# Additive attention layers: the empty nodes' products on 32 rows each, the mean in every row

## Chip, cores, metric

The kernel runs on one core of one Trainium2 chip. The metric is the device time of one execution in microseconds (us), the median of several runs. Engines: PE is TensorE (matrix products; PEld its weight loads), DVE is VectorE, ACT is ScalarE, POOL is GpSimd, SP issues DMAs.

## The reference, cut to what matters

Four graph layers run one after the other on x (16 batches, 1024 nodes, 64 features) with one adjacency matrix; after each, x becomes the layer norm of x plus the layer's result. The first and the third layer are additive attention and share all code that the change touches:

```python
Wh = einsum('bni,io->bno', h, W)
s1, s2 = Wh @ a[:64, 0], Wh @ a[64:, 0]
e = leaky_relu(s1[:, :, None] + s2[:, None, :], 0.2)
e = e + where(adj == 0, -1e9, 0)            # third layer: where(adj > 0, e, -9e15)
attention = softmax(e, axis=2)
h_prime = einsum('bnm,bmo->bno', attention, Wh)
x = layernorm(x + elu(h_prime))
```

A node with no neighbour at all (an empty node) has the same masked score everywhere, so its softmax is uniform and its row of h_prime is the mean of Wh over all 1024 nodes. The kernel adds that case separately.

## The kernel before, in words

The nodes lie in 8 tiles of 128 on the partitions. The opening reads the adjacency, turns it on PE into `keep.mask` (neighbours on partitions) and sums its columns into the degrees. From them `find_empty` (line 419) writes `keep.empty`, 128 rows by 1024 nodes: in the rows that `row_used` names, 0 and 32, it has a one for each empty node, elsewhere zeros. The second layer reads `keep.empty` too (L2015, all 128 rows, its own totals standing in rows 0 and 32).

`additive_layers` (line 480) computes one batch per step, 16 steps in the first and 16 in the third layer; n counts batches over both layers. Each engine has its own written-out order (`gpsimd`, `vector`, `scalar`, `tensor`), tied by semaphores. On PE one step is (line 852):

- `project(n+1)`: `sum_up` (L794) multiplies the sum of x over the nodes (`x_sum`, one column, 128 rows) with the weights and leaves 64 totals in row 0 of `ps_x`; then the projection of all nodes (L803, 8 instructions) and the wide score rows (L809, 2 instructions).
- `multiply_empty(n)` (L832): 16 instructions, each `keep.empty` (128 rows, 64 nodes, loaded as weights) times `mean_row` (128 rows, 65 columns); they start the sums in `ps_out`, one for each of 8 node tiles and 2 column halves. In `mean_row` only row 0 is not zero: 64 means and a one.
- `multiply(n, s, t)` (L845) for the 8 tiles t: 16 instructions each, weights that DVE made (L612) times the values, summed onto the same `ps_out`. Between the tiles stand the small steps for batch n+1: `turn_top` (L816) after tile 0, `turn_x` (L786) after tile 1, `spread_tops` (L821) after tile 2.

DVE makes the weights of a batch (L612, eight times) and between them divides the batch before (L619, L622), reduces the top of the next batch per partition (`find_tile_top`, L589) and, after tile 2's weights, over the partitions out of PSUM (`find_minus_top`, L594, which waits for L816); then come ELU (L628), the copy of the tops (L604) and the norm. ACT copies the projection out of PSUM (`copy_hidden`, L705), right behind it the totals, divided by the node count, into row 0 of `mean_row` (`copy_mean`, L699), and then does exponentials, the factors of the next batch and the norm's squares and writes (L165, L185). `multiply_empty` waits for `copy_mean` and for the divide of the batch before; `mean_row` has two buffers. A product in 32-bit floats is issued as two passes, so each PE instruction here shows as two loads and two products in the trace.

Two lines of the fourth layer serve for comparison. `make_heads` (L1432) has four instructions of 64 rows by 64 columns in a row: row half g and output half g write the first PSUM bank, row half g and the other output half the second; all four lie on different quarters of the array. `multiply_heads` (L1517) uses all 128 rows and alternates between the two column halves.

Of the kernel before, what the change touches and what calls it, by code (L numbers as in the profile page):

```python
# [5 lines left out]
F32 = mybir.dt.float32  # L6
# [3 lines left out]
ACT = mybir.ActivationFunctionType  # L10
AX = mybir.AxisListType

BATCH, NODES, DIM = 16, 1024, 64
P = 128
# [312 lines left out]
def opening(nc, mem, ins, keep, additive, weights):  # L327
# [49 lines left out]
    def gpsimd():  # L377
        pool.memset(keep.ident[:, :], 0.0).then_inc(consts, 1)
        pool.memset(keep.minus_half[:, :], -0.5).then_inc(consts, 1)
        pool.memset(keep.ones_r[:, :].bitcast(F32), 1.0).then_inc(consts, 1)  # L380
        pool.memset(keep.ones[:, :], 1.0).then_inc(consts, 1)
        pool.memset(keep.minus_sum[:, :].bitcast(F32), 0.0).then_inc(consts, 1)
        pool.memset(row_used[:, :], 0.0).then_inc(consts, 1)
        pool.wait_ge(consts, 6)
        for row in (0, LOW):
            pool.memset(row_used[row:row + 1, :], 1.0).then_inc(consts, 1)
        pool.wait_ge(consts, 8)
        for h in range(HALVES):
            pool.memset(keep.minus_sum[h * DIM:(h + 1) * DIM, h * DIM:h * DIM + 1].bitcast(F32), -1.0)\
                .then_inc(consts, 1)  # L390
        pool.wait_ge(consts, 10)
        pool.affine_select(out=keep.ident[:, :], in_=keep.ident[:, :], compare_op=ALU.not_equal, fill=1.0,
                           base=0, pattern=[[-1, P]], channel_multiplier=1).then_inc(consts, 1)
        additive.clear()
        pool.memset(keep.bias_rows[:, :, :], 0.0).then_inc(keep.bias_cleared, 1)
        pool.wait_ge(keep.bias_cleared, 1)
        additive.scale_values(0, 0)
# [19 lines left out]
        dve.wait_ge(copied, TILES - 1)  # L417

    def find_empty():
        dve.wait_ge(consts, 11)  # L420
        dve.wait_ge(degree_ready, 1)
        dve.tensor_scalar(keep.empty[:, :], degree[:, :], 0.0, row_used[:, 0:1], ALU.is_equal, ALU.mult)\
           .then_inc(empty_ready, 1)
# [15 lines left out]
        additive.copy_x(1)  # L439

    def tensor():
        pe.wait_ge(consts, 11)
        for i in range(TILES):
            pe.wait_ge(masked, i + 1)
            if i >= 2:
# [34 lines left out]
def additive_layers(nc, mem, keep):  # L480
# [75 lines left out]

    def clear():
        for s in range(2):
            pool.memset(mean_row[s][:, :], 0.0).then_inc(empty_tile, 1)
        pool.wait_ge(empty_tile, 2)  # L560
        for s in range(2):
            pool.memset(mean_row[s][0:1, DIM:AUG], 1.0).then_inc(empty_tile, 1)
        pool.wait_ge(empty_tile, 4)

    def gpsimd(first, beside):
        for b in range(BATCH):
# [127 lines left out]
    def copy_mean(b):  # L694

        act.wait_ge(total_full, b + 1)
        act.wait_ge(empty_tile, 4)
        wait(act, weights_used, TILES * (b - 1))
        act.activation(mean_row[b % 2][0:1, 0:DIM], ps_x[0:1, total_cols], ACT.Copy, scale=1.0 / NODES)\  # L699
           .then_inc(mean_row_ready, 1)  # L700

    def copy_hidden(b):
# [88 lines left out]
    def sum_up(b):  # L791

        wait(pe, mean_row_ready, b)
        pe.matmul(ps_x[0:1, total_cols], x_sum[b % 2][:, :], keep.w_aug[b // BATCH][:, 0:DIM], start=True, stop=True)\  # L794
          .then_inc(total_full, 1)

    def project(b):
# [26 lines left out]
    def multiply_empty(b):  # L824
# [1 line left out]
        pe.wait_ge(mean_row_ready, b + 1)  # L826
        wait(pe, mixed_ready, 2 * b)
        stage.wait_out(b)
        for i in range(TILES):
            for c in range(COLS):  # L830
                at = i * P + c * SIDE
                pe.matmul(ps_out[c * SIDE:(c + 1) * SIDE, i * WIDE:i * WIDE + AUG],  # L832
                          keep.empty[:, at:at + SIDE].bitcast(F32), mean_row[b % 2][:, :],
                          start=(i % PER_BANK == 0), stop=False, skip_group_check=True)

    def multiply(b, s, t):

# [1614 lines left out]
```

## Time and profile before

| what | us |
|---|---|
| median of 3 runs | 2029.12 (2028.95 to 2029.56) |
| the profiled execution, its own time | 2027.78 |
| its span, first to last instruction | 2025.5 |
| PE busy | 1912.5 (94%) |
| DVE busy | 1624.3 (80%) |
| ACT busy | 1246.0 (62%) |
| granted TensorE clock, mean | 0.978 |

The first additive layer lies at about 45 to 250 us of the span, the second layer after it to about 474, the second use of the additive code (third layer) at 474 to 693, the fourth layer behind. Times in rows are microseconds from the span's start; an engine is busy while it executes an instruction, and PE products are pipelined, so the length of one product is longer than the distance to the next. The granted clock is a share of 2.4 GHz: 1.00 is the upper of two levels, 0.50 (1.2 GHz) the lower.

### The profile page before, as it was taken

Reading aid. Unit: us, or ns where it says so; the run is one execution under the profiler, and the core shown is the slowest. Engines: PE = TensorE matmul, PEld = TensorE weight load, DVE = VectorE, ACT = ScalarE, POOL = GpSimd, SP = SyncE. Lnnn points to the kernel's source line nnn. Section 1 sums busy time; section 2 is a strip of 40 time slices with the busy share of each in tenths; the row PEclk is TensorE's granted clock in tenths of the full one; section 3 lists DMA queues with packets and bytes.
Section 4 is the critical chain, followed back from the end, with each engine's and each line's share of the span. In section 5 each row is a group of like instructions: output and inputs, shape, how many; then the busy total and the mean of one; then the engine's idle time right before and its main releaser. Section 6 shows DMA issues by size and latency. Waiting matters only on the chain.

```text
span 2025.5 us, 51832 instructions
## 1 busy us (share of the span) xinstructions
PE 1912.5 (94%) x22356; PEld 1190.5 (59%) x22356; DVE 1624.3 (80%) x1914; ACT 1246.0 (62%) x2296; POOL 589.6 (29%) x443
## 2 busy tenths in 40 slices
PE   6999878999999799999999999999999999999983
PEld 4888766777888544555545545545455455454542
DVE  2999967887999887788888788888887888888863
ACT  2677766654877676566565665665656656656552
POOL 0233347873333300123122121231221212312215
PEclk7999989998999999999999999999999999999996
DMA  6000000000000001010110100101101001011010
GB/s 173 4 4 3 3 1 1 1 1 2 3 4 3 3 12 32 13 28 12 38 27 12 39 22 18 28 12 38 28 12 39 22 17 28 12 38 27 12 45 15
DMA packets 50363, 42.19 MB, mean 21 GB/s; under 512 B 33112, under 2 KB 36760, under 8 KB 50136
## 3 DMA queue, kind: packets, MB, share of 16 engines
q1 hardware_dynamic: 47752, 38.33, 6.9%
q8 instruction: 176, 2.88, 0.6%
q10 hardware_dynamic: 2384, 0.56, 0.2%
q14 instruction: 51, 0.42, 0.1%
HBM read 25.76 MB, written 4.72 MB: 15 GB/s over the span
## 4 chain that ended last, share of the span: by engine, by line
PE 58%; DVE 4%; POOL 1%; issue 1%; ACT 0%; DMA 0%; SPq 0%; ACTq 0%
PE fourth_ps_out L1517 22%; PE fourth_ps_scores L1467 7%; PE fourth_ps_out L1532 6%; PE fourth_ps_scores L1470 5%; PE fourth_ps_scores L1473 5%; DVE fourth_weights L1178 3%; PE fourth_ps_scores L1491 2%; PE fourth_ps_prep L1432 2%; PE fourth_ps_prep L1442 2%; PE fourth_ps_scores L1494 1%; PE fourth_ps_scores L1500 1%; PE fourth_ps_scores L1497 1%; PE fourth_ps_prep L1424 1%; DVE fourth_cat L1157 1%; PE fourth_ps_prep L1401 1%
## 5 line engine op out<-in xcount | busy, mean ns | idle before, releaser
L1178 DVE TENSOR_TENSOR fourth_weights<-fourth_weights,keep_mask 128x1024 f32<-128x1024 f32 x512 | 666.0, 1342 | 108.9 <-ACT fourth_weights L1336 107.1
L1336 ACT ACTIVATE fourth_weights<-fourth_ps_scores 128x1024 f32<-128x1024 f32 x512 | 497.0, 1024 | 347.4 <-PE fourth_ps_scores L1473 326.0
L1517 PE MATMUL fourth_ps_out<-fourth_weights,fourth_x_stage 128*64 128x512 f32 x2048 | 498.2, 605 | 4.9 <-DVE fourth_weights L1178 4.9
L612 DVE SCALAR_TENSOR_TENSOR additive_weights<-additive_ps_row,additive_gain,keep_mask 128x1024 f32<-128x1024 f32 x256 | 319.2, 1267 | 4.2 <-ACT additive_ps_row L727 4.2
L845 PE MATMUL additive_ps_out<-additive_values,additive_weights 128*64 128x65 f32 x8192 | 282.6, 225 | 27.0 <-DVE additive_weights L612 23.7
L845 PEld LDWEIGHTS additive_ps_out<-additive_values,additive_weights 128*64 128x64 f32 x8192 | 257.8, 139 | 49.4 <-DVE additive_weights L612 37.0
L1517 PEld LDWEIGHTS fourth_ps_out<-fourth_weights,fourth_x_stage 128*64 128x64 f32 x2048 | 124.2, 136 | 251.6 <-issue 216.3
L1467 PE MATMUL fourth_ps_scores<-fourth_g_high,fourth_x_high 64*128 64x512 f32 x1024 | 229.5, 445 | 2.1 <-ACT fourth_weights L1336 2.1
L1467 PEld LDWEIGHTS fourth_ps_scores<-fourth_g_high,fourth_x_high 64*128 64x128 f32 x1024 | 95.9, 183 | 200.7 <-issue 102.2
L1470 PE MATMUL fourth_ps_scores<-fourth_g_high,fourth_x_low 64*128 64x512 f32 x1024 | 202.1, 391 | 0.0
L1473 PE MATMUL fourth_ps_scores<-fourth_g_low,fourth_x_high 64*128 64x512 f32 x1024 | 201.5, 389 | 0.0
L1343 ACT ACTIVATE fourth_weights<-fourth_ps_scores 128x1024 f32<-128x1024 f32 x128 | 125.5, 1026 | 113.0 <-PE fourth_ps_scores L1500 112.6
L1185 DVE TENSOR_TENSOR fourth_weights<-fourth_weights,keep_mask 128x1024 f32<-128x1024 f32 x128 | 153.2, 1237 | 43.1 <-ACT fourth_weights L1343 43.1
L1068 POOL TENSOR_TENSOR fourth_biased<-fourth_mixed,keep_rows_in 128x512 f32<-128x512 f32 x16 | 33.3, 2080 | 439.2 <-DVE fourth_mixed L1193 439.2
L1532 PEld LDWEIGHTS fourth_ps_out<-fourth_h_values,fourth_weights 128*64 128x64 f32 x4096 | 124.6, 138 | 30.0 <-issue 29.0
L1532 PE MATMUL fourth_ps_out<-fourth_h_values,fourth_weights 128*64 128x65 f32 x4096 | 133.3, 223 | 0.9 <-DVE fourth_weights L1185 0.9
L1473 PEld LDWEIGHTS fourth_ps_scores<-fourth_g_low,fourth_x_high 64*128 64x128 f32 x1024 | 96.4, 184 | 22.8
L1470 PEld LDWEIGHTS fourth_ps_scores<-fourth_g_high,fourth_x_low 64*128 64x128 f32 x1024 | 96.5, 185 | 11.1
L176 POOL TENSOR_TENSOR additive_norm_rstd<-additive_norm_variances,keep_minus_half 128x8 f32<-128x8 f32 x32 | 53.4, 1670 | 167.0 <-DVE additive_norm_variances L170 167.0
L185 ACT ACTIVATE keep_x<-additive_norm_y,additive_norm_offset,additive_norm_rstd 128x64 f32<-128x64 f32 x256 | 88.1, 429 | 7.7 <-POOL additive_norm_offset L179 7.7
L165 ACT ACTIVATE additive_norm_squares<-additive_norm_y,additive_norm_minus_mean 128x64 f32<-128x64 f32 x256 | 85.1, 340 | 3.5 <-DVE additive_norm_minus_mean L159 3.5
L545 POOL TENSOR_TENSOR additive_values<-additive_hidden,additive_values 128x512 f32<-128x512 f32 x32 | 33.8, 1057 | 171.2 <-ACT additive_values L724 171.2
(210 smaller groups left out, 2790.5 us busy)
## 6 DMA issues: line engine op xcount, KB each, us to landing
fourth_recip_wide<-recip_out SPq DMA_DIRECT2D x128, 128.0 KB, 2.9
opening_adj<-in_adj SPq DMA_DIRECT2D x8, 512.0 KB, 8.0
fourth_h_high<-fourth_h_high SPq DMA_DIRECT2D x32, 128.0 KB, 2.7
fourth_h_low<-fourth_h_low SPq DMA_DIRECT2D x32, 128.0 KB, 2.4
out<-keep_x SPq DMA_DIRECT2D x16, 256.0 KB, 2.6
dens_out<-fourth_mixture SPq DMA_DIRECT2D x64, 4.0 KB
keep_x<-in_x ACTq DMA_DIRECT2D x1, 512.0 KB, 18.5
fourth_dens<-dens_out SPq DMA_DIRECT2D x32, 8.0 KB, 1.6
```

The lines of the kernel that those rows point to most:

```text
L185: act.activation(x[:, t, :], self.y[n % 2][:, t, :], ACT.Identity, bias=self.offset[:, t:t + 1], scale=self.rstd[:, t:t + 1]).then_inc(x_w ...
L612: dve.scalar_tensor_tensor(out=weights[t % RING][:, :], in0=ps_row[s][:, :], scalar=gain[s][:, t:t + 1], in1=keep.mask[:, t, :].bitcast(F3 ...
L845: last = pe.matmul(ps_out[part, i * WIDE:i * WIDE + AUG], weights[t % RING][:, i * P + c * SIDE:i * P + (c + 1) * SIDE], values[s][:, t, 0 ...
L1178: dve.tensor_tensor(buf, buf, keep.mask[:, st.t, cols(half)].bitcast(F32).unsqueeze(1) .to_broadcast([P, 2, HALF]), ALU.mult).then_inc(wei ...
L1185: dve.tensor_tensor(buf[:, :], buf[:, :], keep.mask[:, 2 * p + u, :].bitcast(F32), ALU.mult)\
L1336: act.activation(weights[st.slot + half][:, :], ps_scores[half][:, :], ACT.Exp)\
L1343: act.activation(weights[slot + u][:, :], ps_scores[u][:, :], ACT.Exp).then_inc(exp_ready, 2)
L1467: pe.matmul(ps_scores[half][:, cols(g)], x_high[s][rows(g), nodes], g_high[pair][rows(g), cols(half)], start=True, stop=False)
L1470: pe.matmul(ps_scores[half][:, cols(g)], x_low[s][rows(g), nodes], g_high[pair][rows(g), cols(half)], start=False, stop=False)
L1473: last = pe.matmul(ps_scores[half][:, cols(g)], x_high[s][rows(g), nodes], g_low[pair][rows(g), cols(half)], start=False, stop=True)
L1517: last = pe.matmul(ps_out[rows(g), cols(half)], x_stage[st.s][:, st.t, g, :], weights[st.slot + half][:, cols(g)], start=(st.t == 0), stop ...
L1532: last = pe.matmul(ps_out[c * SIDE:(c + 1) * SIDE, i * WIDE:i * WIDE + AUG], weights[slot + u][:, i * P + c * SIDE:i * P + (c + 1) * SIDE] ...
```

## The change

`row_used` now has ones in rows 0, 32, 64 and 96, so `keep.empty` holds the same line in four rows. `sum_up` loads `x_sum` repeated into 128 columns, so that the totals come out in all 128 rows of `ps_x`, and `copy_mean` copies all 128 rows. `mean_row` is set to ones beforehand in place of zeros. `multiply_empty` takes 32 rows of `keep.empty` and `mean_row` for each instruction, a different quarter for each of four in a row: quarters 0 and 1 for the two column halves of a tile of the first PSUM bank, quarters 2 and 3 for those of a tile of the second bank. The tiles come in the order 0, 4, 1, 5, 2, 6, 3, 7 in place of 0 to 7.

```diff
-        for row in (0, LOW):
+        for row in range(0, P, LOW):
             pool.memset(row_used[row:row + 1, :], 1.0).then_inc(consts, 1)
...
     def clear():
         for s in range(2):
-            pool.memset(mean_row[s][:, :], 0.0).then_inc(empty_tile, 1)
+            pool.memset(mean_row[s][:, :], 1.0).then_inc(empty_tile, 1)
         pool.wait_ge(empty_tile, 2)
-        for s in range(2):
-            pool.memset(mean_row[s][0:1, DIM:AUG], 1.0).then_inc(empty_tile, 1)
-        pool.wait_ge(empty_tile, 4)
...
-        act.activation(mean_row[b % 2][0:1, 0:DIM], ps_x[0:1, total_cols], ACT.Copy, scale=1.0 / NODES)\
+        act.activation(mean_row[b % 2][:, 0:DIM], ps_x[:, total_cols], ACT.Copy, scale=1.0 / NODES)\
            .then_inc(mean_row_ready, 1)
...
-        pe.matmul(ps_x[0:1, total_cols], x_sum[b % 2][:, :], keep.w_aug[b // BATCH][:, 0:DIM], start=True, stop=True)\
+        pe.matmul(ps_x[:, total_cols], x_sum[b % 2][:, :].to_broadcast([P, P]), keep.w_aug[b // BATCH][:, 0:DIM], start=True, stop=True)\
           .then_inc(total_full, 1)
...
-        for i in range(TILES):
-            for c in range(COLS):
-                at = i * P + c * SIDE
-                pe.matmul(ps_out[c * SIDE:(c + 1) * SIDE, i * WIDE:i * WIDE + AUG],
-                          keep.empty[:, at:at + SIDE].bitcast(F32), mean_row[b % 2][:, :],
-                          start=(i % PER_BANK == 0), stop=False, skip_group_check=True)
+        for k in range(PER_BANK):
+            for h in range(HALVES):
+                for c in range(COLS):
+
+                    i, quarter = h * PER_BANK + k, (COLS * h + c) * LOW
+                    at = i * P + c * SIDE
+                    pe.matmul(ps_out[c * SIDE:(c + 1) * SIDE, i * WIDE:i * WIDE + AUG],
+                              keep.empty[quarter:quarter + LOW, at:at + SIDE].bitcast(F32),
+                              mean_row[b % 2][quarter:quarter + LOW, :],
+                              start=(k == 0), stop=False, skip_group_check=True)
```

The rest of the diff counts the semaphores of the constants (11 becomes 13, `empty_tile` 4 becomes 2). On PE, the rows of a batch from the last tiles of the batch before to tile 1 stood so (out<-in by name, then rows and columns of what is written, then how many instructions):

```order
27 L845 MATMUL additive_ps_out<-additive_values,additive_weights 64x65 x80
28 L794 MATMUL additive_ps_x<-keep_w_aug,additive_x_sum 1x64
29 L803 MATMUL additive_ps_x<-keep_w_aug,additive_x_turned 128x65 x8
30 L809 MATMUL additive_ps_row<-additive_x_turned,keep_w_wide 128x512 x2
31 L832 MATMUL additive_ps_out<-additive_mean_row,keep_empty 64x65 x16
32 L845 MATMUL additive_ps_out<-additive_values,additive_weights 64x65 x16
33 L816 MATMUL additive_ps_x<-keep_ident,additive_tile_top 1x128
```

and stand now, at the same place:

```order
27 L846 MATMUL additive_ps_out<-additive_values,additive_weights 64x65 x80
28 L791 MATMUL additive_ps_x<-keep_w_aug,additive_x_sum 128x64
29 L800 MATMUL additive_ps_x<-keep_w_aug,additive_x_turned 128x65 x8
30 L806 MATMUL additive_ps_row<-additive_x_turned,keep_w_wide 128x512 x2
31 L832 MATMUL additive_ps_out<-additive_mean_row,keep_empty 64x65 x16
32 L846 MATMUL additive_ps_out<-additive_values,additive_weights 64x65 x16
33 L813 MATMUL additive_ps_x<-keep_ident,additive_tile_top 1x128
```

No step has moved; the sum writes 128 rows in place of one, and the 16 instructions of the empty nodes keep their number and the size of what they write.

## Rows read from the trace of the kernel before

**Rows 1.** The page's first part: busy us (share of the span), instructions.
```profile
PE 1912.5 (94%) x22356; PEld 1190.5 (59%) x22356; DVE 1624.3 (80%) x1914; ACT 1246.0 (62%) x2296; POOL 589.6 (29%) x443
```

**Rows 2.** Stretches: length; busy PE, PEld, DVE, ACT, POOL; granted clock; DMA, GB/s.
```profile
62.00:200.00 138.00, 132.34 (x3290) 113.38 (x3286) 125.91 (x187) 100.88 (x347) 43.72 (x45) 1.00 0.01 4
545.00:660.00 115.00, 109.96 (x2748) 94.44 (x2748) 105.80 (x156) 87.54 (x298) 37.23 (x36) 1.00 0.01 3
```

**Rows 3.** Waits of DVE at 30 to 760 us: total, times, longest.
```profile
DVE additive_top_pair L594 <- PE additive_ps_x L816: 31.8, 30, 3.0
```

**Rows 4.** Timeline, weight loads (PEld) in one batch: start, length, [idle before <-releaser].
```profile
111.00 1.01 PEld L845 LDWEIGHTS additive_ps_out<-additive_values,additive_weights 128*64 128x64 f32 x32 [0.25 <-DVE additive_weights L612]
...
112.08 0.09 PEld L794 LDWEIGHTS additive_ps_x<-keep_w_aug,additive_x_sum 128*1 128x1 f32 x2
112.28 0.97 PEld L803 LDWEIGHTS additive_ps_x<-keep_w_aug,additive_x_turned 64*128 64x128 f32 x16
...
114.24 1.01 PEld L832 LDWEIGHTS additive_ps_out<-additive_mean_row,keep_empty 128*64 128x64 f32 x32 [0.76 <-ACT additive_mean_row L699]
...
115.16 1.02 PEld L845 LDWEIGHTS additive_ps_out<-additive_values,additive_weights 128*64 128x64 f32 x32
...
116.25 0.09 PEld L816 LDWEIGHTS additive_ps_x<-keep_ident,additive_tile_top 128*1 128x1 f32 x2
116.56 1.01 PEld L845 LDWEIGHTS additive_ps_out<-additive_values,additive_weights 128*64 128x64 f32 x32 [0.22 <-issue]
```

**Rows 5.** Timeline, PEld around the spreading of the tops, a batch earlier.
```profile
105.96 0.29 PEld L821 LDWEIGHTS additive_ps_x<-additive_top_pair,keep_ones 1*128 1x128 f32 x2
106.27 2.88 PEld L845 LDWEIGHTS additive_ps_out<-additive_values,additive_weights 128*64 128x64 f32 x96
```

**Rows 6.** Timeline, DVE and ACT in the same two batches.
```profile
103.31 0.28 DVE L594 TENSOR_REDUCE additive_top_pair<-additive_ps_x 1x1 f32<-1x128 f32 x1 [1.00 <-PE additive_ps_x L816]
...
113.94 0.20 ACT L699 ACTIVATE additive_mean_row<-additive_ps_x 1x64 f32<-1x64 f32 x1
116.67 0.28 DVE L594 TENSOR_REDUCE additive_top_pair<-additive_ps_x 1x1 f32<-1x128 f32 x1 [1.01 <-PE additive_ps_x L816]
```

**Rows 7.** Timeline, PE in the fourth layer: eight products each of two lines.
```profile
917.18 1.09 PE L1432 MATMUL fourth_ps_prep<-fourth_mixture,keep_post 64*64 64x512 f32 x8
...
949.69 1.89 PE L1517 MATMUL fourth_ps_out<-fourth_weights,fourth_x_stage 128*64 128x512 f32 x8
```

**Rows 8.** ACT by line, 60 to 260 and 245 to 455 us: busy, mean ns | idle.
```profile
L185 ACT ACTIVATE keep_x<-additive_norm_y,additive_norm_offset,additive_norm_rstd 128x64 f32<-128x64 f32 x112 | 38.5, 429 | 2.4 <-POOL additive_norm_offset L179 2.4
L722 ACT ACTIVATE additive_gain<-additive_below 128x8 f32<-128x8 f32 x14 | 2.8, 200 | 0.0
L699 ACT ACTIVATE additive_mean_row<-additive_ps_x 1x64 f32<-1x64 f32 x14 | 2.7, 196 | 0.0
...
L1916 ACT ACTIVATE second_turned<-second_ps_out 128x512 f32<-128x512 f32 x29 | 16.8, 578 | 1.0 <-PE second_ps_out L2015 1.0
L1922 ACT ACTIVATE second_logs<-second_ps_back 128x256 f32<-128x256 f32 x29 | 10.7, 369 | 0.3 <-PE second_ps_back L2022 0.2
```

**Rows 9.** The odd batches: timeline, and the clock of one stretch.
```profile
50.67 0.28 DVE L594 TENSOR_REDUCE additive_top_pair<-additive_ps_x 1x1 f32<-1x128 f32 x1 [1.09 <-PE additive_ps_x L816]
246.84 1.15 PE L832 MATMUL additive_ps_out<-additive_mean_row,keep_empty 128*64 128x65 f32 x32 [1.13 <-DVE additive_mixed L622]
...
474.40:478.00 3.60, 3.52 (x64) 3.56 (x64) 1.12 (x1) 0.00 (x0) 1.52 (x2) 0.50 0.02 5
474.44 1.84 PEld L832 LDWEIGHTS additive_ps_out<-additive_mean_row,keep_empty 128*64 128x64 f32 x32 [2.71 <-issue]
476.13 1.89 PEld L845 LDWEIGHTS additive_ps_out<-additive_values,additive_weights 128*64 128x64 f32 x32
478.52 0.28 DVE L594 TENSOR_REDUCE additive_top_pair<-additive_ps_x 1x1 f32<-1x128 f32 x1 [2.99 <-PE additive_ps_x L816]
491.23 0.28 DVE L594 TENSOR_REDUCE additive_top_pair<-additive_ps_x 1x1 f32<-1x128 f32 x1
```

More of the change, by code:

```diff
@@ L384, in gpsimd @@
         pool.wait_ge(consts, 6)
-        for row in (0, LOW):
+        for row in range(0, P, LOW):
             pool.memset(row_used[row:row + 1, :], 1.0).then_inc(consts, 1)
-        pool.wait_ge(consts, 8)
+        pool.wait_ge(consts, 10)
         for h in range(HALVES):
@@ L390, in gpsimd @@
                 .then_inc(consts, 1)
-        pool.wait_ge(consts, 10)
+        pool.wait_ge(consts, 12)
         pool.affine_select(out=keep.ident[:, :], in_=keep.ident[:, :], compare_op=ALU.not_equal, fill=1.0,
@@ L419, in find_empty @@
     def find_empty():
-        dve.wait_ge(consts, 11)
+        dve.wait_ge(consts, 13)
         dve.wait_ge(degree_ready, 1)
@@ L441, in tensor @@
     def tensor():
-        pe.wait_ge(consts, 11)
+        pe.wait_ge(consts, 13)
         for i in range(TILES):
@@ L696, in copy_mean @@
         act.wait_ge(total_full, b + 1)
-        act.wait_ge(empty_tile, 4)
+        act.wait_ge(empty_tile, 2)
         wait(act, weights_used, TILES * (b - 1))
-        act.activation(mean_row[b % 2][0:1, 0:DIM], ps_x[0:1, total_cols], ACT.Copy, scale=1.0 / NODES)\
+        act.activation(mean_row[b % 2][:, 0:DIM], ps_x[:, total_cols], ACT.Copy, scale=1.0 / NODES)\
            .then_inc(mean_row_ready, 1)
```

## The prediction

> **What bounds the kernel now.** I read the page's first part, then the stretches of the two additive layers, then what the engines wait for there, then one batch in order of time. Over the whole span PE is busy 94% and DVE 80% [rows 1], a mean over four layers with different limits. In the additive stretches DVE is busy 91 to 92% and PE 96%, at a granted clock of 1.00 [rows 2], so each is nearly full and the question is who waits for whom. DVE has one large wait there: the reduction that takes the maximum out of PSUM (L594) waits for PE's turning product (L816), 30 times, 31.8 us together [rows 3]. One of these belongs to the opening and one to the second layer; 28 lie in additive batches.
>
> The order of time shows the loop. A batch lasts 13.36 us: L594 starts at 103.31 and 116.67 [rows 6]. From L594 on DVE works nearly without a gap up to the weights of tile 7, which release PE at 111.00. From there the path lies on PE: the 16 instructions of tile 7, the sum (L794, 112.08), the projection (L803, 112.28), the wide rows (L809), the empty nodes (L832, 114.24), tile 0 (L845, 115.16), the turning product (L816, 116.25) [rows 4]. DVE meanwhile does its 4.7 us and then stands 1.01 us until 116.67 [rows 6]. So in such a batch each nanosecond added to or taken from PE between 111.00 and 116.6 changes the batch by as much, as long as DVE still waits: at most 1.0 us a batch.
>
> **The change, part by part.** *The sum (L794)* now loads 128 columns, x_sum repeated, in place of one. All durations come from neighbours. L794 starts and the next line's loads follow 0.20 us later; L816, also with one-column loads but 128 moving columns, takes 0.31 [rows 4]. The difference, two products with 64 columns more, is 0.11, so 64 columns cost 0.055 and what is left, 0.09, is the gap that PE leaves before the loads of a line with another shape. L821 has 128-column loads and only two moving columns, and also takes 0.31 [rows 5]: less the gap, 0.11 for each of its two loads, one after the other. The new sum: two loads 0.22, the last product 0.055, the gap 0.09, together 0.365, so **+0.16 us**. Bounds: 0 if the loads go beside tile 7's products, +0.22 if nothing overlaps. I take 0.16, since L821's row is the same load and shows it uncovered.
>
> *The empty nodes' products (L832)*: 16 instructions, two passes each, hence 32 loads and products, 0.92 us until the next line's loads [rows 4]. That is 16 steps of 0.058, and 65 columns of one product cost 0.056 by the number above: two products go side by side, one for each column half. With four row quarters, four consecutive products sit on different parts of the array. The nearest row is L1432, on two row halves and two column halves: its eight products of 512 columns take 1.09 us, where L1517's eight, on column halves alone, take 1.89 [rows 7]. The difference, 0.80, is two products' time (512 columns, 8 x 0.055 = 0.44 each): L1432 runs four abreast in two steps, L1517 two abreast in four. So I cost the new stage at 8 steps of 0.058, its first loads 0.055, and a gap of 0.09 before tile 0, which it did not need before, since L832 and L845 had one shape: 0.62 in place of 0.92, **-0.30 us**. Bounds: -0.30, and +0.15 if only two go abreast (16 steps again, plus gap and loads). I take four abreast, by the row with the same kind of placement.
>
> L1432 also lets row halves 0 and 1 write one PSUM bank at once, on different column halves, as quarters 0 and 1 do here [rows 7]. The Trainium skill speaks against that: "TensorEngine Tiling (Array Packing)", section Restrictions and Gotchas, says that different row tiles cannot access the same PSUM bank at the same time. By that rule quarters 0 and 1 take turns, two go abreast, and the sum is that of the slower rival below; by the row it is the -0.30.
>
> *The copy of the mean (L699)* goes from 1 to 128 rows of 64 columns, and it must end before L832 starts. It takes 0.196 [rows 8]. From 128x512 at 0.578 and 128x256 at 0.369 [rows 8] a 128x64 copy out of PSUM extrapolates to 0.21; L185, 128x64 but with two operands from memory, takes 0.429 [rows 8]. I take 0.20, since L722, 128 rows with a constant factor, needs 0.200 [rows 8]. It ends at 114.14 now and L832's loads start at 114.24, as soon as L809's products and the gap are over; both ends move by the same 0.16, so it stays covered, by some 0.04. If it cost 0.43, that cover is gone and L832 starts 0.19 later.
>
> *Constants*: two one-element memsets more and two fewer on POOL, at 2.5 us, while the loads of the adjacency run: 0. *Who waits for the sum*: the projection, ACT's copy of it (L705), and behind that DVE's L589 all come up to 0.16 later; what DVE loses there comes off its wait at L594, which stands behind it, so 0.
>
> *Sum.* A regular batch: 0.16 - 0.30 = **-0.14 us**; DVE's wait falls from 1.00 to 0.86. Of the 28 waiting batches two are the first of their layer. Layer one's first batch (L594 at 50.67, wait 1.09) has its sum long before, covered by the opening: -0.30. Layer three's first batch runs L832 at a granted clock of 0.50 (1.2 GHz) in 1.69 us [rows 9]; halved steps save about 0.6, but the clock comes up near 478, and what arrives earlier runs longer at the low level: -0.3 to -0.6, taken as -0.45. Two more of the third layer, the one at 491.23 [rows 9] and another like it, show no wait; they may give 0.1 together. The last batch of a layer has no L594; there L832 waits for DVE (1.13 us [rows 9]) and DVE paces what follows: 0. Total: 26 x 0.14 + 0.30 + 0.45 + 0.1 = **4.5 us**. The profiled execution, 2027.78 us, would take 2023.3. Its own time is 1.3 us under the median of the three runs, 2029.12; against that median I predict **2024.6 us**.
>
> **The rivals.** *1. The sum's wide loads cost nothing*, as they go beside tile 7's products: -0.30 in 26 batches, 26 x 0.16 = 4.2 us more, 2020.4 us. For it: within L832 and L845 a step of 0.058 has room for no load beside its products, so loads do run beside products. Against: a gap already stands before L794, whose one-column loads start only after tile 7's products.
> *2. The copy of the mean becomes what L832 waits for.* At a price halfway to L185's 0.429 or at all of it [rows 8], L832 starts 0.08 to 0.19 later and eats most of the 0.14 or more than all. With 0.85 left from the odd batches: 2027.0 to 2029.5, nearly no change. Against: L722's row.
> *3. The quarters go only two abreast* (slower). Place: L832. 16 steps of 0.058 plus gap and uncovered loads is +0.15, with the sum +0.31 in 28 batches, +9 us: 2038 us. It decides as soon as a step of four costs more than 0.078 (0.14 / 7 above 0.058). For it: no row here has products of 32 rows. Against: L1432's row. The rule of the Trainium skill's tiling page, quoted above, would bring about this case.
>
> **How the numbers follow.** Forecast 0.64, rival 1 0.08, rival 2 0.18, rival 3 0.10. The forecast's own range, with steps of 0.058 to 0.066, and the sum at +0.12 to +0.22, has batches of -0.18 to -0.02, so 2023.4 to 2027.7, and with the 0.6 us by which the three runs differ below it, from 2022.8. The range asked for holds the forecast and rival 2 and leaves out rivals 1 and 3: 2022.4 to 2029.5, with 0.4 more at the low end for the odd batches. About 0.2%, 4.1 us, is what a measurement of this kernel can tell from no change, and the forecast lies just beyond that line (2025.0). Two thirds of the forecast and rival 1 give faster: 0.50. The rest of the forecast and rival 2 give no change: 0.39. Rival 3 and a trace of rival 2 give slower: 0.11.
>
> **What would show it.** In the profile after: L832's loads to tile 0's loads in 0.6 us with 32 products still (right), 1.0 or more (rival 3). The sum to the projection in 0.36 (right) or 0.20 (rival 1). The copy of the mean near 0.2 us and PE not waiting for it past the gap (right), or L832 starting only behind it (rival 2). DVE's wait at L594 at 0.86, the batch at 13.22 us. The forecast is wrong if L594 waits as long as before, or if the clock in the additive stretches falls below 1.00.

## The result and the profile after

| | us | runs |
|---|---|---|
| before, beside it | 2029.34 (2024.57 to 2030.54) | 6 |
| after | 2020.25 (2018.79 to 2025.6) | 6 |
| ratio | 0.9964, 95% 0.9948 to 0.9981 | |
| profiled execution of after | 2025.6, span 2023.3, clock 0.976 | 1 |

The change is faster by 0.36%, and 2020.25 lies below the range I gave (2022.4 to 2029.5). The execution of after that was profiled (last row) is the slowest of the six and only 2.2 us faster than the profiled execution of before (2027.78). So the two traces, taken whole, explain neither the 0.36% nor my miss; they must be read stage by stage, beside further executions. First the stage that the prediction is about. The timeline of one batch of after, first on PE and its loads, then ACT and DVE (start, length, [idle before <-releaser]):

```profile
111.22 0.30 PEld L791 LDWEIGHTS additive_ps_x<-keep_w_aug,additive_x_sum 128*128 128x128 f32 x2
...
111.58 0.97 PEld L800 LDWEIGHTS additive_ps_x<-keep_w_aug,additive_x_turned 64*128 64x128 f32 x16
...
113.24 0.22 ACT L696 ACTIVATE additive_mean_row<-additive_ps_x 128x64 f32<-128x64 f32 x1
...
113.53 0.56 PEld L832 LDWEIGHTS additive_ps_out<-additive_mean_row,keep_empty 32*64 32x64 f32 x32 [0.76 <-ACT additive_mean_row L696]
113.54 0.69 PE L832 MATMUL additive_ps_out<-additive_mean_row,keep_empty 32*64 32x65 f32 x32
...
114.16 1.01 PEld L846 LDWEIGHTS additive_ps_out<-additive_values,additive_weights 128*64 128x64 f32 x32
...
115.66 0.28 DVE L591 TENSOR_REDUCE additive_top_pair<-additive_ps_x 1x1 f32<-1x128 f32 x1 [0.85 <-PE additive_ps_x L813]
```

The reduction a batch earlier, the waits of DVE (total, times, longest), and the two additive stretches:

```profile
102.45 0.28 DVE L591 TENSOR_REDUCE additive_top_pair<-additive_ps_x 1x1 f32<-1x128 f32 x1 [0.84 <-PE additive_ps_x L813]
```

```profile
DVE additive_top_pair L591 <- PE additive_ps_x L813: 27.1, 30, 2.6
```

```profile
62.00:200.00 138.00, 132.34 (x3339) 113.17 (x3336) 127.80 (x189) 102.97 (x353) 43.37 (x45) 1.00 0.01 4
545.00:660.00 115.00, 109.96 (x2762) 94.27 (x2762) 107.35 (x156) 90.15 (x312) 35.53 (x34) 1.00 0.01 3
```

Read against [rows 4]: from the sum's loads to the projection 0.36 us (0.20 before; I forecast 0.365). From the empty nodes' loads to tile 0's 0.63 (0.92 before; forecast 0.62). The copy of the mean takes 0.22 and ends at 113.46, ahead of the loads at 113.53. The loads' row names the copy as what ended their idle time, as [rows 4] do for before, but it does not set their start: in before, in after and in both halves of the change (experiment 1) they start 1.01 us after the first product of the wide rows, with the copy over 0.08 to 0.10 us earlier. A batch lasts 115.66 - 102.45 = 13.21 us, against 13.36 in [rows 6] (forecast 13.22), DVE's wait is 0.85 (1.00 before, forecast 0.86), and the waits add up to 27.1 in place of 31.8 [rows 3]. The clock stays at 1.00. PE is busy for the same 132.34 and 109.96 us of the stretches as in [rows 2] and DVE for 1.9 and 1.6 more: the same engines, with more work done in the stretch.

So the mechanism in the additive layers is the predicted one. To see where the rest lies I cut each trace at the same instructions; each number is the time between two such points, and from top to bottom they add up to the span. A "top" is the reduction L594 (L591 in after). Five traces of after and four of before (first the ones read so far, then those of the repeats further down):

| stretch | before, four traces | after, five traces |
|---|---|---|
| opening, to `find_empty` | 45.84, 43.31, 41.96, 45.64 | 45.87, 45.52, 45.72, 46.49, 46.02 |
| to the first batch's top reduction (L594, L591) | 4.83, all | 4.52, all |
| 14 batches of the first layer | 186.20 to 186.23 | 184.15 to 184.16 |
| to the second layer | 14.98 to 15.00 | 15.05 to 15.07 |
| second layer, its first to its last batch | 188.22, 188.20, 189.84, 188.26 | 189.92, 189.65, 186.88, 189.78, 186.78 |
| to the third layer's first top | 38.42 to 38.50 | 38.01 to 38.04 |
| 14 batches of the third layer | 187.07 to 187.10 | 185.08 to 185.18 |
| from there to DVE's first products of the fourth layer (L1140, L1141) | 21.07, 21.73, 23.74, 21.09 | 19.97, 19.97, 19.96, 19.97, 19.97 |
| from there to the first of DVE's last 40 masked weights | 1214.1 to 1214.4 | 1214.0 to 1214.4 |
| tail, from the first to the last of these 40 | 91.21, 92.31, 92.39, 90.85 | 93.21, 93.21, 93.09, 93.19, 92.23 |
| from there to the end | 33.3, all | 33.3, all |

The additive stretches repeat to 0.1 us. By the first trace of each, after has 0.31 + 2.05 + 0.40 + 1.93 = **4.7 us** less there; the way to the second layer is 0.06 longer. The step from the third layer into the fourth has at least **1.1 us** less, which I had not foreseen. The opening, the second layer and the tail differ by up to 4 us from one execution to the next of the same kernel; in the first trace of after they came out long. The tail is 1.3 us longer on average in after's five traces than in before's four. Whether the change has a part in that, so few traces do not tell.

### The profile page after: what moved, and what is told of

It is laid out like the page before. It is cut to its first block, busy times and chain, and to the rows that moved or that the text cites. A ratio compares the mean times of both kernels' runs of the same rounds, so it can differ in the third digit from the quotient of the medians.

```text
span 2023.3 us, 51832 instructions
## 1 busy us (share of the span) xinstructions
PE 1910.4 (94%) x22356; PEld 1187.5 (59%) x22356; DVE 1623.4 (80%) x1914; ACT 1246.9 (62%) x2296; POOL 588.7 (29%) x443
## 4 chain that ended last, share of the span: by engine, by line
PE 59%; DVE 4%; POOL 1%; issue 1%; ACT 0%; DMA 0%; SPq 0%; ACTq 0%
PE fourth_ps_out L1518 22%; PE fourth_ps_scores L1468 7%; PE fourth_ps_out L1533 6%; PE fourth_ps_scores L1471 5%; PE fourth_ps_scores L1474 5%; DVE fourth_weights L1179 3%; PE fourth_ps_scores L1492 2%; PE fourth_ps_prep L1433 2%; PE fourth_ps_prep L1443 2%; PE fourth_ps_scores L1501 1%; PE fourth_ps_scores L1495 1%; PE fourth_ps_scores L1498 1%; PE fourth_ps_prep L1425 1%; DVE fourth_cat L1158 1%; PE fourth_ps_prep L1402 1%
## 5 line engine op out<-in xcount | busy, mean ns | idle before, releaser
L1069 POOL TENSOR_TENSOR fourth_biased<-fourth_mixed,keep_rows_in 128x512 f32<-128x512 f32 x16 | 33.3, 2080 | 439.2 <-DVE fourth_mixed L1194 439.2
L545 POOL TENSOR_TENSOR additive_values<-additive_hidden,additive_values 128x512 f32<-128x512 f32 x32 | 33.8, 1057 | 168.6 <-ACT additive_values L721 168.6
```

## The experiments

**1. One half of the change at a time.** `sum_wide_only` is the kernel before with the wide sum alone (the copy stays on row 0, the empties' 16 instructions on all rows), `quarters_only` is the kernel after with before's one-column sum and copy. The latter leaves out the mean in rows 32, 64 and 96, so three quarters of the empties add ones in place of the mean.

```diff
 # quarters_only
-        pe.matmul(ps_x[:, total_cols], x_sum[b % 2][:, :].to_broadcast([P, P]), keep.w_aug[b // BATCH][:, 0:DIM], start=True, stop=True)\
+        pe.matmul(ps_x[0:1, total_cols], x_sum[b % 2][:, :], keep.w_aug[b // BATCH][:, 0:DIM], start=True, stop=True)\
...
-        act.activation(mean_row[b % 2][:, 0:DIM], ps_x[:, total_cols], ACT.Copy, scale=1.0 / NODES)\
+        act.activation(mean_row[b % 2][0:1, 0:DIM], ps_x[0:1, total_cols], ACT.Copy, scale=1.0 / NODES)\
```

Expected of the sum alone: 

> The kernel before with one part of the change: the sum loads x_sum repeated in 128 columns; the copy stays on row 0 and the empty nodes' products on 128 rows. Theory A (PE from tile 7 to the turning product is the path, and two loads of 128 columns, one after the other, are what the wide sum adds): sum to projection 0.36 us, a regular batch 13.52 us, DVE wait in L594 1.16; 26 x 0.16 = 4.2 us slower, ratio 1.002. Rival (the sum's loads are free and the gain of the quarters is only 0.15): batch 13.36, ratio 1.000.

Expected of the quarters alone: 

> The changed kernel with the sum and the copy of the mean as before (one column, row 0): the rows 32, 64 and 96 of mean_row then hold ones instead of the mean, so the empty nodes of three of four products get ones; all instructions of the quarters stay. Theory A: L832 to tile 0 0.63 us, a regular batch 13.06 us, DVE wait 0.70; about 8.7 us faster than the kernel before, ratio 0.9957, 4.2 us under the changed kernel. Rival (the sum costs nothing): batch 13.21 as in the changed kernel.

Measured: the sum alone 2033.19 us, ratio to before 1.0025 (1.0014 to 1.0036); the quarters alone 2021.46, ratio 0.9971 (0.9961 to 0.9982). Timeline of `sum_wide_only`:

```profile
110.07 0.30 PEld L794 LDWEIGHTS additive_ps_x<-keep_w_aug,additive_x_sum 128*128 128x128 f32 x2
110.43 0.97 PEld L803 LDWEIGHTS additive_ps_x<-keep_w_aug,additive_x_turned 64*128 64x128 f32 x16
...
114.82 0.28 DVE L594 TENSOR_REDUCE additive_top_pair<-additive_ps_x 1x1 f32<-1x128 f32 x1 [1.16 <-PE additive_ps_x L816]
```

and of `quarters_only`:

```profile
109.09 0.56 PEld L832 LDWEIGHTS additive_ps_out<-additive_mean_row,keep_empty 32*64 32x64 f32 x32 [0.76 <-ACT additive_mean_row L696]
...
109.71 1.01 PEld L846 LDWEIGHTS additive_ps_out<-additive_values,additive_weights 128*64 128x64 f32 x32
...
111.21 0.28 DVE L591 TENSOR_REDUCE additive_top_pair<-additive_ps_x 1x1 f32<-1x128 f32 x1 [0.69 <-PE additive_ps_x L813]
```

DVE's wait moves by exactly what PE's piece does: 1.00 + 0.16 = 1.16, and 1.00 - 0.31 = 0.69. The 14 batches of the first layer last 188.47 and 181.92 us, so +0.16 and -0.31 us a batch against 186.20. The two terms of my sum are thus each measured alone, and they add up.

The time of the quarters alone missed its expectation: 4.2 us under the changed kernel was expected, and its median lies 2.7 us above that of the changed kernel beside it (2018.8, experiment 2). Its runs stood at a mean granted clock of 0.976, those at 0.979. By the means of the runs and the 1.4 us for each 0.001 found below, it lies some 4 us under the changed kernel at one clock.

**2. Both kernels again**, with no edit, on the same chip. Expected of after: 

> The changed kernel once more. Theory A (the additive layers give about 4.5 us, by 0.148 us in each regular batch; what the timed runs showed beyond that, and the 5 to 6 us between runs of one and the same kernel, is time at the lower granted clock in the second layer's first 80 us and in the last 60 us of the fourth, which falls differently from run to run): batch 13.21 us and DVE wait 0.85 in L591 again; the low stretches of the second layer cost another amount than in the first trace; the runs lie near 2019 to 2020 and near 2025, as before, and the median ratio comes out anywhere from 0.995 to 0.999. Theory B (the change itself shortens the rest, since it shifts what follows): the second layer and the tail come out as in the first trace, and the ratio is 0.9964 within 0.0005.

Expected of before: 

> The kernel before once more, for a second trace of it. Theory A: batch 13.36 us and DVE wait 1.00 in L594 again, but the stretches at 250 to 330 us and after 1950 us differ from the first trace by one or two us each, with other granted clocks; ratio to itself 1.000 within 0.002. Theory B: these stretches come out as in the first trace, and no run lies below 2027.

Measured: after 2018.8 (2018.3 to 2024.83), ratio 0.9964 (0.9951 to 0.9978); before 2027.89 (2024.4 to 2031.71), ratio to itself 1.001 (1.0002 to 1.0019). Their traces are the second numbers in the table. What differs from run to run is the mean granted clock that each run lists, and the time goes with it. Of all timed runs of both kernels for which it is listed, those of the repeats below among them:

| mean clock | before, mean us (runs) | after, mean us (runs) |
|---|---|---|
| 0.980 | 2024.5 (8) | 2018.7 (6) |
| 0.979 | 2026.0 (27) | 2019.7 (2) |
| 0.978 | 2027.3 (13) | 2021.4 (11) |
| 0.977 | 2027.7 (18) | 2021.5 (7) |
| 0.976 | 2029.9 (47) | 2025.0 (11) |
| 0.975 | 2031.5 (6) | 2026.0 (1) |

One line through both columns (one slope, two levels) falls by 1.4 us for each 0.001 of the clock, and at one clock after lies 5.7 us under before (5.4 to 6.0). That agrees with the 4.7 + 1.1 = 5.8 us of the stretches. With no regard to the clock the means differ by 6.1 us (2028.1 of all 125 runs of before, 2022.0 of 38 of after). The repeat of after alone would fit theory B: the same ratio, a second layer and a tail as in the first trace. Theory B fell with the repeat of before, whose runs begin at 2024.4 and whose tail is 1.1 us longer than in the first trace, and with the third trace of after, whose second layer is 3.0 us shorter than in its first. Theory A is right about the additive layers and the clock, and short by the step into the fourth layer.

**3. The pace alone.** `after_filled` keeps every instruction of the change and adds two small copies on DVE to each batch, so that a batch lasts as long as before.

```diff
             if ahead:
                 find_top(n + 1)
+                for k in range(2):
+                    dve.tensor_copy(filler[:, n, k, :], keep.minus_half[:, :])
```

Expected: 

> Two small copies on VectorE are added to each additive batch behind the next batch's search for its top value, some 0.06 to 0.07 us each, so that a batch lasts about as long as in the kernel before (13.34 us in place of 13.21) while the change's instructions stay. The copies write to a tile that nothing reads. Theory A: about 30 x 0.13 = 3.9 us above the changed kernel, near 2023 to 2026 by its granted clock. A rival of A, in which the pace of the additive batches sets the granted clock of what follows: the mean granted clock falls to before's too, and the time reaches 2027 or more. Theory B: the 2.5 us beyond the additive layers stay.

Measured: 2027.31 us, ratio to before 0.9999 (0.999 to 1.0009), mean clock 0.9774 against 0.9775 of after. The timeline:

```profile
100.71 0.28 DVE L592 TENSOR_REDUCE additive_top_pair<-additive_ps_x 1x1 f32<-1x128 f32 x1 [0.85 <-PE additive_ps_x L816]
101.58 0.22 DVE L652 COPY additive_filler<-keep_minus_half 128x8 f32<-128x8 f32 x2
...
114.07 0.28 DVE L592 TENSOR_REDUCE additive_top_pair<-additive_ps_x 1x1 f32<-1x128 f32 x1 [0.85 <-PE additive_ps_x L816]
```

The batch is back at 13.36 us and the time at before's. That is 1.3 us above the 2023 to 2026 that were expected, and in the profiled execution two places outside the filler's own cost account for more than that. One batch of the first layer lasts 14.33 us, as L159, one of DVE's small products for the norm, takes 1.34 us there in place of 0.15 (experiment 7 deals with it). And the step into the fourth layer takes 21.42 us in place of 19.97: the 1.1 us are gone, though every instruction of the change is there. DVE's wait stays at 0.85, since what stands on DVE behind L592 holds up PE's next round by as much: the loop runs through both engines. The mean clock did not move with the pace, so the rival that ties the two together has no support here.

**4. The sum somewhere else.** If PE's way between tile 7 and the turning product sets the batch, the sum's 0.36 us should vanish where PE waits anyway. `sum_early` computes the sum of batch n+2 behind tile 5 of batch n.

```diff
             if ahead:
-                project(n + 1)
+                project(n + 1, with_sum=b == 0)
...
+                if t == 5 and b + 2 < BATCH:
+                    pe.wait_ge(x_ready, n + 3)
+                    sum_up(n + 2)
```

Expected: 

> The sum's product of batch n+2 moves from between two projections to behind tile 5's products of batch n, where TensorE waits for VectorE in every regular batch. Its 0.36 us then stands beside that wait. Theory A (TensorE's way from one projection to the mix of the batch sets the period): a batch 13.21 - 0.36 = 12.85 us, VectorE's wait for the products 0.85 - 0.36 = 0.49 us, 26 regular batches x 0.36 = 9.4 us off, median near 2010. A rival (VectorE's own work or the copies on ScalarE set the period once 0.3 us are gone): a batch of about 13.0 us and 4 to 6 us off. If the sum's place did not matter: no difference.

Measured: 2014.85 us, ratio to before 0.9937 (0.9925 to 0.995). The timeline:

```profile
100.75 0.28 DVE L591 TENSOR_REDUCE additive_top_pair<-additive_ps_x 1x1 f32<-1x128 f32 x1 [0.49 <-PE additive_ps_x L814]
...
106.65 0.30 PEld L791 LDWEIGHTS additive_ps_x<-keep_w_aug,additive_x_sum 128*128 128x128 f32 x2
...
107.17 1.01 PEld L847 LDWEIGHTS additive_ps_out<-additive_values,additive_weights 128*64 128x64 f32 x32 [0.23 <-DVE additive_weights L609]
...
113.60 0.28 DVE L591 TENSOR_REDUCE additive_top_pair<-additive_ps_x 1x1 f32<-1x128 f32 x1 [0.49 <-PE additive_ps_x L814]
```

A batch of 12.85 us and a wait of 0.49, both to the digit; the sum now stands ahead of tile 6, for which PE still waits 0.23 us. The 14 batches of the first and of the third layer last 179.41 and 180.57 us, together 9.3 less than after's. The time is 5.4 us under after's first median and 7.7 under that of the same set (2022.55, experiment 6), not the 9.4 expected: its runs stood at a mean clock of 0.976 to 0.977, and its step into the fourth layer took 21.85 us, 1.9 more than after's. At one clock it lies 9 us under after.

**5. The sum in four narrow pieces.** Four products of 32 columns in place of one of 128 in `sum_up`:

```diff
+        for c in range(0, P, LOW):
+            last = pe.matmul(ps_x[c:c + LOW, total_cols], x_sum[b % 2][:, :].to_broadcast([P, LOW]),
+                             keep.w_aug[b // BATCH][:, 0:DIM], start=True, stop=True)
```

Expected: 

> The sum in every row is computed by four products of 32 columns, one for each column quarter, in place of one of 128 columns. If loads of narrow tiles are shorter and the four products stand abreast (theory A): from the sum to the projection about 0.25 us in place of 0.36, a batch 13.10 us, about 2.9 us off the changed kernel. If the loads take their turns: four pairs of loads, 0.4 us or more, and 1 to 2 us slower than the changed kernel.

Measured: 2018.77 us, ratio to before 0.9962 (0.9949 to 0.9974). The timeline:

```profile
110.34 0.16 PEld L792 LDWEIGHTS additive_ps_x<-keep_w_aug,additive_x_sum 128*32 128x32 f32 x8
...
110.58 0.97 PEld L802 LDWEIGHTS additive_ps_x<-keep_w_aug,additive_x_turned 64*128 64x128 f32 x16
...
114.66 0.28 DVE L591 TENSOR_REDUCE additive_top_pair<-additive_ps_x 1x1 f32<-1x128 f32 x1 [0.74 <-PE additive_ps_x L815]
```

0.24 us from the sum to the projection in place of 0.36, the wait 0.74 in place of 0.85: eight narrow loads last 0.16 us together where two of 128 columns last 0.30. The 14 batches of the first layer are 1.58 us shorter, 0.11 each, as expected; those of the third are 1.3 shorter, and the step into the fourth layer is 1.6 longer. The median lies 3.8 us under that of after in the same set (2022.55), the mean 2.6. With five and seven runs, and clocks that differ, the times alone do not size the gain.

**6. Five more sets of the two kernels**, to see whether the step into the fourth layer is always shorter. Expected of after, the first time: 

> The changed kernel a third time, to see how its time and its granted clock go together. Theory A (the change gives 4.7 us in the two additive layers, and what the timed runs show beyond that is time at a higher granted clock elsewhere, which another set of runs need not show): median between 2018 and 2025, each run's time following its mean granted clock by about 1.5 us per 0.001; in the profile the additive layers 4.7 us shorter than before's whatever the clock. Theory B (the change also shortens the rest): the profile shows the opening, the second layer or the tail shorter than before's at the same granted clock.

The two sets of before: 

> The kernel before once more, beside three more sets below on the same chip. So far its runs at a mean granted clock of 0.979 took 2025.8 us and those at 0.976 took 2030.2. Theory A (the change acts in the additive layers alone, and all other differences are time at the lower granted clock in four places: the opening, the second layer's first third, the step from the second additive layer to the fourth, and the tail): the additive batches as long as in the other traces of before (186.2 and 187.1 us for 14 periods), the four places anywhere between their lengths so far, 42.2 to 45.9, 187.9 to 190.0, 20.0 to 22.4 and 91.2 to 93.2 us.

> As the other set of the kernel before: theory A any length in the four places, theory C 21 us or more in the step to the fourth layer.

The other two of after: 

> The changed kernel once more. Theory A: additive batches 184.1 and 185.1 us for 14 periods; the step from the second additive layer to the fourth (20.0 us in three traces of three so far, against 21.1 and 21.7 in the two of before) now and then at the lower clock too, about 1.5 us longer. Theory C (shorter batches also keep that step at the full clock): 20.0 us again, every time, and before about 21 to 22.

> As the other set of the changed kernel: theory A 2018 to 2026 us by its granted clock, on average 4.7 us under before's at the same clock; theory C 20.0 us in the step to the fourth layer and some 6 us under before's on average.

Measured: after 2022.55, 2023.42 and 2021.48 us, ratios 0.9973 (0.996 to 0.9986), 0.9975 (0.9967 to 0.9984) and 0.9973 (0.9963 to 0.9984); before 2029.22 and 2029.37, ratios 0.9999 and 1.0004. The step took 19.96 or 19.97 us in all five traces of after, and 21.07 to 23.74 in the four of before: theory A fell at this point, and the numbers of theory C came (one trace of before lies above its 21 to 22). Its reason did not: `quarters_only`, `sum_quarters` and `sum_early` have still shorter batches, and their clock falls to 0.50 in this step, which takes 21.36, 21.58 and 21.85 us. The traces show three pieces in the step.

*First*, DVE's ELU (L628, L625) comes 0.31 us earlier after the divide (L622, L619) in all ten traces with quarters, `quarters_only` included, and in none of the six with the old empties, `sum_wide_only` included: the empties of the last batch do stand on the path. In before, then in after:

```profile
675.60 0.69 DVE L622 TENSOR_TENSOR additive_mixed<-additive_ps_out,additive_recip 128x512 f32<-128x512 f32 x1
...
681.45 0.69 DVE L628 SCALAR_TENSOR_TENSOR additive_elu<-additive_expd,additive_mixed 128x512 f32<-128x512 f32 x1 [2.69 <-ACT additive_expd L735]
```

```profile
671.90 0.69 DVE L619 TENSOR_TENSOR additive_mixed<-additive_ps_out,additive_recip 128x512 f32<-128x512 f32 x1
...
677.44 0.69 DVE L625 SCALAR_TENSOR_TENSOR additive_elu<-additive_expd,additive_mixed 128x512 f32<-128x512 f32 x1 [2.39 <-ACT additive_expd L732]
```

*Second*, DVE's L159 took 1.03 us in three of four traces of before and at most 0.23 in those of after. *Third*, PE's clock falls within this step in nine of the 16 traces: in two of the four of before and in all seven of the kernels with an edit, but in none of the five of after. The second piece, in the trace of before,

```profile
671.87 1.03 POOL L1063 COPY fourth_x_stage<-keep_x 128x1008 f32<-128x1008 f32 x1
671.90 1.02 DVE L159 TENSOR_SCALAR additive_norm_minus_mean<-additive_norm_sums 128x8 f32<-128x8 f32 x1
```

and of after:

```profile
669.00 0.22 DVE L159 TENSOR_SCALAR additive_norm_minus_mean<-additive_norm_sums 128x8 f32<-128x8 f32 x1
...
669.13 1.03 POOL L1064 COPY fourth_x_stage<-keep_x 128x1008 f32<-128x1008 f32 x1
```

In before GpSimd's copy starts just ahead of L159 (0.02 us), and L159 ends with it; in after L159 comes first. POOL's instructions come 0.16 us later relative to DVE here, whose batch got shorter by about as much.

**7. The overlap taken away in the kernel before.** `before_copy_held` lets GpSimd's copy wait for L159; `early_copy_held` is `sum_early` with the same wait. Two lines, beside one that hands the semaphore on:

```diff
         pool.wait_ge(additive.x_written, TILES * (BATCH + b + 1))
+        if b == 0:
+            pool.wait_ge(additive.mean_ready, 4 * BATCH - 4)
```

Expected: 

> The kernel before, with one wait added: GpSimd's first copy into fourth_x_stage (L1063) waits until VectorE's product L159 of that batch is done. In three of the four traces of before L159 took 1.03 us there and ended with GpSimd's copy, which had started 0.02 to 0.03 us ahead of it; in the fourth, and in all traces of the changed kernel, it took 0.15 to 0.22 us and the copy started later. Theory D (while GpSimd's copy runs VectorE's L159 stands still, and the change gains 0.8 us there only because it shifts the copy behind L159): L159 takes at most 0.25 us, the step from the second additive layer to the fourth takes 20.3 us at the full clock in place of 21.1, and the whole time is up to 0.8 us under before's at the same clock, too little to be told by the times. Theory E (L159's length has another cause): 1.03 us again now and then, and 21.1 us.

> The kernel with the sum's product behind tile 5, with the same wait added. There L159 took 0.57 us and ended with GpSimd's product L545, which no wait of this run touches, so that L159 stays near 0.57 us by theory D. The times: as without the wait, near 2012 at a mean clock of 0.978, 2015 at 0.976, and some 9 us under the changed kernel at the same clock.

Measured: `before_copy_held` 2027.88 us, ratio 1.0001 (0.9992 to 1.0009); `early_copy_held` 2014.44 us, ratio 0.9934 (0.992 to 0.9947). The timelines of the first and of the second:

```profile
669.98 0.15 DVE L159 TENSOR_SCALAR additive_norm_minus_mean<-additive_norm_sums 128x8 f32<-128x8 f32 x1
...
670.30 1.02 POOL L1066 COPY fourth_x_stage<-keep_x 128x1008 f32<-128x1008 f32 x1 [0.28 <-DVE additive_norm_minus_mean L159]
```

```profile
656.32 1.06 POOL L545 TENSOR_TENSOR additive_values<-additive_hidden,additive_values 128x512 f32<-128x512 f32 x1 [3.04 <-ACT additive_values L721]
656.82 0.58 DVE L159 TENSOR_SCALAR additive_norm_minus_mean<-additive_norm_sums 128x8 f32<-128x8 f32 x1
```

L159 is 0.15 us long once the copy stands behind it, and 0.58 where another GpSimd instruction still has 0.56 us to run. In this step of all 16 traces: in 13 a GpSimd instruction had started 0.007 us or more ahead of L159 and ran on for 0.19 us or more, and L159 ends 0.018 to 0.028 us after it; in the three others, with the copy 0.003 us ahead, behind, or held, and under 0.08 us left of L545, L159 takes 0.149. The 14.33 us batch of `after_filled` shows the same: L159 took 1.34 us beside GpSimd instructions that had started 0.02 us ahead of it. Theory D held for L159. Its other half, 20.3 us for the step, did not come: the step took 21.73, as the way behind the ELU was 1.5 us longer, at the lower clock. Stretches (length; busy PE, PEld, DVE, ACT, POOL; clock; DMA) around the fourth layer's first products, in `before_copy_held` and in after:

```profile
679.70:683.70 4.00, 1.91 (x32) 1.81 (x32) 3.23 (x4) 1.58 (x5) 1.09 (x1) 0.66 0.00 0
683.70:687.70 4.00, 3.60 (x40) 2.64 (x38) 2.28 (x2) 0.00 (x0) 0.00 (x0) 0.50 0.00 0
```

```profile
678.70:682.70 4.00, 2.13 (x42) 1.64 (x44) 3.04 (x5) 1.36 (x5) 0.87 (x1) 1.00 0.00 0
682.70:686.70 4.00, 2.57 (x66) 2.18 (x64) 4.00 (x4) 0.00 (x0) 0.00 (x0) 1.00 0.00 0
```

In both PE stands 3.02 us here waiting for DVE's weights; in one the clock falls to the lower level, 1.2 GHz, before that wait is over, in the other not. It also fell there in the second trace of before, where L159 took 0.15 us as well; of the three traces of before whose L159 took 1.03 it stayed up in two. So the 0.8 us taken from DVE here did not come out at the end. Whether taking them brought the lower clock, and what decides between two such near cases, no run here shows.

## Why the prediction was wrong

**Right: the additive layers.** The sum +0.16 (measured 0.16, alone and in the whole), the empties -0.30 (-0.29 in the whole, -0.31 alone), four abreast; the copy 0.22 for an estimate of 0.20, covered; the batch 13.21 for 13.22; the wait 0.85 for 0.86. The first batch of the first layer gave 0.31 for 0.30, the first of the third 0.40 for 0.45. The 28 batches between gave 4.0 for 3.7. Together 4.7 us for 4.5 in the additive layers.

**The rivals** fell in the trace: the sum's loads are not free (0.36, not 0.20), the copy did not become the wait, and the quarters do not take turns. That the measured 2020.25 is nearly the 2020.4 of rival 1 is chance: its mechanism is not in the trace. For the quarters, the 32 products start four at a time, in 8 steps of 0.058 us, while quarters 0 and 1 write the same bank; 16 steps would have made the 0.63 us to tile 0 1.07 by the rival's working. The Trainium skill, "TensorEngine Tiling (Array Packing)", section Restrictions and Gotchas, says that different row tiles cannot access one PSUM bank at the same time. The trace does not agree with that for quarters that write different column halves, and the measurement decides.

**Wrong: "The last batch of a layer ...: 0."** That held for the first layer (15.00 and 15.06 us to the second layer). It did not hold for the third: there the empties give 0.31, and GpSimd's copy no longer holds DVE up for 0.8. I had priced the last batch from L832 in the first layer alone [rows 9] and never read the step into the fourth. The 0.31 belong to the change. The 0.8 are luck of the timing: the second trace of before goes without that delay too, and the other kernels with quarters lose 1.2 to 1.5 us to the lower clock in this step. The Trainium skill, "SBUF — State Buffer", section SBUF: two separate sides, says that a GpSimd instruction and a VectorE instruction in a two-port mode take one pair of ports as an exclusive lock: the first to start has it for the whole instruction, and the other blocks. The 1.02 us of an instruction that otherwise takes 0.15 agree, if L159 runs in such a mode, which no trace shows.

**Wrong: the range.** I took "the 0.6 us by which the three runs differ" for the run-to-run spread and their median, 2029.12, for the place of before. Over 125 runs before lies between 2024.0 and 2031.7, mean 2028.1; over 38 runs after lies between 2018.1 and 2026.0, median 2022.2. Below the 2023.4 of the forecast's own terms the range held only those 0.6 us and 0.4 for the odd batches. From 2024.6 to the measured 2020.25 are 4.4 us: 1.0 from the starting point, 0.2 from the additive layers, 1.1 from the step into the fourth layer, which makes 2022.3, the mean of the 38 within 0.3. The other 2 us are chance in the median of six runs: four lie at 2018.8 to 2020.4 and two at 2025.3 to 2025.6, their mean is 2021.6, and the median takes the lower group. The median of all 38 is 0.2 us under the range. With the 4.1 us between before's mean and its fastest run in place of the 0.6, the range would have reached below 2020. The page before already showed a mean clock of 0.978, with the stretches in which it was low, and 0.002 of it are 3 us. Two sums of the prediction are off by a little: batches of -0.18 give 2023.6 at the low end, not 2023.4, and rival 2 begins at 2026.7, not 2027.0; neither would have changed the outcome.

## What to carry to other kernels

Price a change from rows of the stage that it touches, and then also read the step out of that stage: there other engines meet in a new order, and 1.1 of 5.8 us came from it, 0.8 of them by a timing that the next edit can undo. Before a range is set, ask what share of the time hangs on the clock: three close runs say nothing of the spread. In a loop through two engines look for work that can move to where its engine waits for the other anyway: moving the sum behind tile 5 gave 9 us at one clock, more than the 5.7 of the change itself, and it is the fastest version here (2014.85, and 2014.44 with the held copy, which can't be told apart).

## What the hardware showed

- Products of 32 rows by 64 columns on four row quarters and two column halves start four abreast, one step of 0.058 us for four, also when two quarters write different halves of one bank's rows.
- Eight loads of 32 columns last 0.16 us, two of 128 columns 0.30.
- DVE's L159 ends 0.02 to 0.03 us after a GpSimd instruction that started ahead of it: 0.15 us alone, up to 1.03 in the step into the fourth layer. A lead of 0.007 us was enough in one trace, one of 0.003 us was not in another.
- The mean granted clock of identical executions lies between 0.975 and 0.980, at 1.4 us for each 0.001, from few places: the opening, the second layer, the step into the fourth, the tail. In the one trace with 0.8 us of delay taken away ahead of that step, some 1.5 us were spent at the lower clock.
